# The first tile's softplus in four PSUM regions

## The diff under test

The first tile's raw steps go to four PSUM regions, one for each direction. Its `w` and its log go to slots 4 to 7 and 8 to 11 of the product buffer `prod`, which the loop fills later, in place of the two slots each of `t_w` and `t_l`. TensorE waits for VectorE's copies of C ahead of the steps; it adds four terms for all directions, then the fifth for all. ScalarE makes Abs, Relu, Exp and plus one direction by direction, then four logs, then four deltas. The main loop's calls get the slots as arguments and do what they did.

```diff
--- before.py
+++ after.py
@@ -387,6 +387,10 @@
         dA = [a.ps(f"dA{i}", [P, L]) for i in range(2)]
         states = a.ps("states", [P, L])
         ysum = a.ps("ysum", [P, L])
+
+        first = (ysum, states, dA[0], dA[1])
+        first_w = [prod[:, NK + k] for k in range(NK)]
+        first_l = [prod[:, 2 * NK + k] for k in range(NK)]
         loaded = [sems(f"scan_loaded{i}") for i in range(2)]
         a_loaded = [sems(f"scan_a_loaded{i}") for i in range(2)]
         b_loaded = [sems(f"scan_b_loaded{i}") for i in range(2)]
@@ -463,9 +467,9 @@
 
         @block.tensor
         def _(pe):
-            def halves(weights, moving, start, stop):
+            def halves(weights, moving, start, stop, out=ysum):
                 for h in range(NH):
-                    mm = pe.matmul(ysum[:, h * HF:(h + 1) * HF], weights, moving[:, h * HF:(h + 1) * HF], start=start,
+                    mm = pe.matmul(out[:, h * HF:(h + 1) * HF], weights, moving[:, h * HF:(h + 1) * HF], start=start,
                                    stop=stop, skip_group_check=True)
                 return mm
 
@@ -477,24 +481,24 @@
                                    skip_group_check=True)
                 return mm
 
-            def steps(k):
-                halves(wdt[:, k, :], xd, True, True).then_inc(dts_ready, 1)
-
-            def add_term(i, k, s):
+            def steps(k, out=ysum):
+                halves(wdt[:, k, :], xd, True, True, out).then_inc(dts_ready, 1)
+
+            def add_term(i, k, s, w, l, out=ysum):
 
 
                 if i == 0:
                     for h in range(NH):
-                        pe.matmul(ysum[:, h * HF:(h + 1) * HF], pick[:], ones[:], start=True, stop=False,
+                        pe.matmul(out[:, h * HF:(h + 1) * HF], pick[:], ones[:], start=True, stop=False,
                                   skip_group_check=True)
                 elif i == 1:
-                    halves(minus[:], t_w[:, k % 2], False, False)
+                    halves(minus[:], w, False, False, out)
                 elif i == 2:
-                    halves(ident[:], t_u[:, k], False, False)
+                    halves(ident[:], t_u[:, k], False, False, out)
                 elif i == 3:
-                    halves(ident[:], delta[:, s, k], False, False)
+                    halves(ident[:], delta[:, s, k], False, False, out)
                 else:
-                    halves(ident[:], t_l[:, k % 2], False, True).then_inc(summed, 1)
+                    halves(ident[:], l, False, True, out).then_inc(summed, 1)
 
             def add_product(n, last):
                 flipped(ysum, prod[:, n % PR], False, last).then_inc(p_done, 1)
@@ -510,17 +514,18 @@
                     mm = pe.transpose(dA[b][:, m * P:(m + 1) * P], prod[:, b, m * P:(m + 1) * P], ident[:])
             mm.then_inc(c_turned, 1)
             pe.wait_ge(steps_loaded, 32)
+            pe.wait_ge(c_ready, NB)
             for k in range(NK):
-                if k:
-                    pe.wait_ge(raw, k)
-                steps(k)
+                steps(k, first[k])
             for k in range(NK):
-                pe.wait_ge(raw, NK)
-                if k:
-                    pe.wait_ge(delta_ready, k)
+
+                pe.wait_ge(raw, k + 1)
+                pe.wait_ge(plus_one, k + 1)
+                for i in range(4):
+                    add_term(i, k, 0, first_w[k], first_l[k], first[k])
+            for k in range(NK):
                 pe.wait_ge(logged, k + 1)
-                for i in range(5):
-                    add_term(i, k, 0)
+                add_term(4, k, 0, first_w[k], first_l[k], first[k])
             pe.wait_ge(delta_ready, NK)
             with pe.Fori(0, TILES // 2) as pair:
                 for s in range(2):
@@ -558,7 +563,7 @@
                             elif term == 4:
                                 pe.wait_ge(logged, t * NK + (NK + k_next + 1))
                             if 0 <= term < 5:
-                                add_term(term, k_next, 1 - s)
+                                add_term(term, k_next, 1 - s, t_w[:, k_next % 2], t_l[:, k_next % 2])
                         if i == SKIP_AT:
                             pe.wait_ge(delta_ready, t * NK + 2 * NK)
                             pe.wait_ge(d_ready, t * 3 + (1 + 3))
@@ -575,23 +580,23 @@
                 act.wait_ge(a_made, count + 1)
                 act.activation(a_par[:, s], a_par[:, s], ACT.Identity, scale=-1.0).then_inc(a_made, 1)
 
-            def take_raw(k, s):
+            def take_raw(k, s, out=ysum):
                 bias = bd[:, s, k:k + 1]
-                src = turned(ysum[:]) if k % 2 else plain(ysum[:])
+                src = turned(out[:]) if k % 2 else plain(out[:])
                 act.activation(plain(t_u[:, k]), src, ACT.Abs, bias=bias)
                 act.activation(plain(delta[:, s, k]), src, ACT.Relu, bias=bias).then_inc(raw, 1)
 
             def decay(k):
                 act.activation(t_u[:, k], t_u[:, k], ACT.Exp, scale=-1.0).then_inc(decayed, 1)
 
-            def plus(k):
-                act.activation(t_w[:, k % 2], t_u[:, k], ACT.Identity, bias=1.0).then_inc(plus_one, 1)
-
-            def log(k):
-                act.activation(t_l[:, k % 2], t_w[:, k % 2], ACT.Ln).then_inc(logged, 1)
-
-            def take_delta(k, s):
-                act.activation(delta[:, s, k], ysum[:], ACT.Identity).then_inc(delta_ready, 1)
+            def plus(k, w):
+                act.activation(w, t_u[:, k], ACT.Identity, bias=1.0).then_inc(plus_one, 1)
+
+            def log(w, l):
+                act.activation(l, w, ACT.Ln).then_inc(logged, 1)
+
+            def take_delta(k, s, out=ysum):
+                act.activation(delta[:, s, k], out[:], ACT.Identity).then_inc(delta_ready, 1)
 
             def turn_back(o, i):
                 act.activation(plain(back[:, o % HC]), turned(dA[i % 2][:]), ACT.Identity).then_inc(turned_back, 1)
@@ -605,20 +610,17 @@
             make_a(0, 0)
             for k in range(NK):
                 act.wait_ge(dts_ready, k + 1)
-                take_raw(k, 0)
-            act.wait_ge(raw, NK)
+                take_raw(k, 0, first[k])
+                act.wait_ge(raw, k + 1)
+                decay(k)
+                act.wait_ge(decayed, k + 1)
+                plus(k, first_w[k])
             for k in range(NK):
-                decay(k)
+                act.wait_ge(plus_one, k + 1)
+                log(first_w[k], first_l[k])
             for k in range(NK):
-                if k >= 2:
-                    act.wait_ge(summed, k - 1)
-                act.wait_ge(decayed, k + 1)
-                plus(k)
-                act.wait_ge(plus_one, k + 1)
-                log(k)
                 act.wait_ge(summed, k + 1)
-                take_delta(k, 0)
-            act.wait_ge(c_ready, NB)
+                take_delta(k, 0, first[k])
             with act.Fori(0, TILES // 2) as pair:
                 for s in range(2):
                     t = pair * 2 + s
@@ -657,10 +659,10 @@
                             if i == PLUS_AT[k_next]:
                                 act.wait_ge(decayed, made + 1)
                                 act.wait_ge(summed, made - 1)
-                                plus(k_next)
+                                plus(k_next, t_w[:, k_next % 2])
                             if i == LOG_AT[k_next]:
                                 act.wait_ge(plus_one, made + 1)
-                                log(k_next)
+                                log(t_w[:, k_next % 2], t_l[:, k_next % 2])
                         if i == A_AT:
                             act.wait_ge(a_loaded[1 - s], pair * 16 + (16 * (s + 1)))
                             make_a(1 - s, t * 2 + 2)
```

## What the kernel has to compute

```python
x_dbl = jnp.einsum('bkdl,cd->bkcl', xs, x_proj_weight)        # xs: four orders of the image
dts = jnp.einsum('bkrl,kdr->bkdl', x_dbl[:, :, :R], dt_projs_weight)
delta = jax.nn.softplus(dts + dt_projs_bias[None, :, :, None])
A = -jnp.exp(A_logs).reshape(K, DI, N)
# _selective_scan, per step of 1024, for each of 16 states:
dA = jnp.exp(dt[..., None] * A)
h = dA * h + (dt * ut)[..., None] * bt[:, :, None, :]
y = jnp.sum(h * ct[:, :, None, :], axis=-1)
```

## The kernel as it stood

| what | before |
|---|---|
| time, median of 3 runs | 7913.14 us (7908.06 to 7916.74) |
| profiled execution | 7906.38 us, span 7904.6 us |
| PE / DVE / ACT / POOL busy, whole span | 81% / 72% / 57% / 54% |
| stretch 605 to 684 us: PE, DVE, ACT, POOL busy | 50.47, 0.00, 27.23, 16.13 us |
| the same stretch: granted clock of PE | 0.72 |
| first and last decay `dA` (line 636) start | 683.8 and 4794.3 us |
| VectorE's recurrences (line 711), x1536 | 1755.8 + 1744.2 us, 2286 and 2271 ns each |
| GpSimd's `g` (line 700), x1536 | 3590.1 us, 2379 ns each |

### Its profile

How to read it: one execution, slowest core, us unless ns; L and a number is a source line. 1 busy time by engine, 2 the same in 40 slices (tenths; PEclk the granted TensorE clock), 3 DMA queues, 4 the chain that set the end, 5 groups by cost and what they waited for, 6 DMA issues and landing times. The chain is left out here.

```text
span 7904.6 us, 82613 instructions
## 1 busy us (share of the span) xinstructions
PE 6386.9 (81%) x27562; PEld 3905.4 (49%) x27562; DVE 5696.3 (72%) x4670; ACT 4474.1 (57%) x4663; POOL 4240.3 (54%) x1818
## 2 busy tenths in 40 slices
PE   8996777777777777777777777989788889799998
PEld 3443555555556555555555554344344434345554
DVE  5545999999999999999999995411499489203551
ACT  1116777887777787777777773201388245003550
POOL 0005999999999999999999992200000068000000
PEclk9997898989998888899888998999899989899999
DMA  2111111111111111111111113101311100112112
GB/s 86 62 69 48 56 59 56 62 61 59 56 59 56 59 62 59 57 58 59 56 59 59 61 57 128 64 29 36 45 31 32 41 4 0 48 67 66 48 40 76
DMA packets 192734, 432.91 MB, mean 55 GB/s; under 512 B 70635, under 2 KB 75243, under 8 KB 192188
## 3 DMA queue, kind: packets, MB, share of 16 engines
q1 hardware_dynamic: 192396, 428.64, 16.8%
HBM read 341.15 MB, written 87.43 MB: 54 GB/s over the span
## 5 line engine op out<-in xcount | busy, mean ns | idle before, releaser
L700 POOL TENSOR_TENSOR scan_g<-scan_b_row,scan_dtu 128x1024 f32<-128x1024 f32 x1536 | 3590.1, 2379 | 273.8 <-PE scan_states L475 259.9
L636 ACT ACTIVATE scan_dA<-scan_delta,scan_a_par 128x1024 f32<-128x1024 f32 x1536 | 1711.2, 1118 | 321.4 <-DVE scan_g L711 297.3
L711 DVE TENSOR_TENSOR_SCAN scan_dA<-scan_dA,scan_g 128x1024 f32<-128x1024 f32 x768 | 1755.8, 2286 | 163.8 <-ACT scan_dA L636 162.1
L711 DVE TENSOR_TENSOR_SCAN scan_g<-scan_dA,scan_g 128x1024 f32<-128x1024 f32 x768 | 1744.2, 2271 | 92.0 <-ACT scan_dA L636 92.0
L475 PE MATMUL scan_states<-scan_ident,scan_g 128*128 128x128 f32 x6144 | 988.6, 314 | 948.6 <-DVE scan_prod L717 933.9
L475 PEld LDWEIGHTS scan_states<-scan_ident,scan_g 128*128 128x128 f32 x6144 | 826.4, 163 | 1163.3 <-issue 1123.0
L597 ACT ACTIVATE scan_back<-scan_dA 128x1024 f32<-128x1024 f32 x769 | 786.2, 1022 | 490.9 <-DVE scan_dA L711 479.7
L475 PE MATMUL scan_states<-scan_ident,scan_back 128*128 128x128 f32 x6144 | 918.1, 299 | 127.2 <-ACT scan_back L597 127.1
L475 PEld LDWEIGHTS scan_states<-scan_ident,scan_back 128*128 128x128 f32 x6144 | 805.2, 156 | 366.8 <-ACT scan_back L597 236.9
L690 POOL TENSOR_TENSOR scan_dtu<-scan_delta,scan_xc 128x1024 f32<-128x1024 f32 x96 | 252.3, 2628 | 671.6 <-ACT scan_delta L594 666.9
L1500 DVE TENSOR_REDUCE att_top<-att_ps_s 128x1 f32<-128x1024 f32 x320 | 390.8, 1221 | 245.1 <-PE att_ps_s L1401 211.4
(11 more groups left out here) (196 smaller groups left out, 8331.8 us busy)
## 6 DMA issues: line engine op xcount, KB each, us to landing
scan_b_row<-xdbl_dram SPq DMA_DIRECT2D x384, 512.0 KB, 3.6
scan_xc<-xc_dram SPq DMA_DIRECT2D x25, 512.0 KB, 3.1
y_dram<-scan_yt SPq DMA_DIRECT2D x25, 512.0 KB, 5.5
z_dram<-pin_zt SPq DMA_DIRECT2D x24, 512.0 KB, 2.7
xc_dram<-pin_xc SPq DMA_DIRECT2D x24, 512.0 KB, 4.0
out_y<-y_dram SPq DMA_DIRECT2D x4, 3072.0 KB, 10.6
out_z<-z_dram SPq DMA_DIRECT2D x4, 3072.0 KB, 11.8
proj_o<-o SPq DMA_DIRECT2D x8, 1536.0 KB, 6.6
```

Source lines behind the costliest of these rows:

```text
L636: act.activation(dA[i % 2][:], delta[:, s, k], ACT.Exp, scale=a_par[:, s, k * NS + n:k * NS + n + 1]).then_inc(exp_ready, 1)
L700: pool.tensor_tensor(turned(unit) if k % 2 else plain(unit), plain(b_row[:, n % 2]), plain(dtu[:, k]), ALU.mult).then_inc(g_ready, 1)
L711: v.tensor_tensor_scan(x if k % 2 else y, x, y, 0.0, ALU.mult, ALU.add).then_inc(scanned, 1)
```

## A guess before measuring

VectorE bounds the scan, which waits for the first deltas, so an earlier start passes on nearly whole. The last delta gains 36 us; after GpSimd's part 32 us are left at the fourth recurrence: 7880 us, likely 7866 to 7895.

## On the chip

About level: a run takes 0.4% less time than it did.

The changed kernel took 7880.03 us (median of 7 runs, 7869.18 to 7888.06), the kernel before 7909.28 us (median of 7 runs, 7902.32 to 7916.74): a ratio of 0.996, with a 95% interval of 0.9949 to 0.9972, that is 22 to 40 us of 7909. The medians are 29.25 us apart.

A forecast was written before the change was run, and what follows sets the result against it.

The forecast's parts named there:

- The mechanism: Before the first recurrence: four regions end ScalarE's and TensorE's waits direction by direction; last delta 36 us earlier.
- Who sets the pace after: First tile's stage: TensorE sets the pace after ScalarE's plus one; last delta near 646 us instead of 682.49 us.
- The term that was mis-sized: TensorE's first-tile raw steps: four step products at 3.06 us each, from about 603.7 to 616 us.
- its last line: Whole kernel: 7880 us, 0.42% less, likely 7866 to 7895 us; faster by over 0.2% has chance 0.90.
- What GpSimd gave back: After the first deltas: four dtu and four g take 20 us; fourth recurrence near 661 us, leaving 32 us gain.
- That the lag would not grow: Scan after the fourth recurrence: GpSimd's g, 2.3 us, is faster than the recurrence's share of 2.5 us.
- The other side: First tile: TensorE stays at lower clock, last delta near 675 us; GpSimd loses 10 us; about 7916 us.

## Review

### Why the prediction was right

The prediction was 7880 us, 33 us under the 7913 us measured until then; the changed kernel took 7880.03 us, 29.25 us under a kernel before of 7909.28 us. The mechanism was the one named, and the gain 3.9 us smaller than forecast. That the two times agree to 0.03 us is luck: the kernel before, too, came out 3.9 us lower in the larger set of runs.

**The cause.** The scan could not start before the first tile's four deltas, and these were held up by ScalarE and TensorE handing one PSUM region back and forth: ScalarE waited 50.6 us for TensorE in that stretch before the change and 14.9 us after it (the sum of its waits from the first raw step to the last delta). That is 35.7 us, and the first recurrence came 34.75 us earlier (counted from TensorE's first product). With the raw steps alone put side by side the fourth recurrence came 14.6 us earlier than before and the kernel took 7895.6 us; with the sums alone side by side it came 20.8 us earlier and the kernel took 7889.75 us, against 7915.87 us of the kernel before in the same set of runs. The whole change makes 29.8 us there. Neither half holds the gain alone. What the new order and the slots would give with one region throughout was not measured.

**Not the clock by itself.** After the change TensorE's terms ran at the higher clock, all but the first (1.00 from 620 to 649 us), while three of the four sums before began at the lower one and the other fell to it after 1 us. But with the old order kept and spare products in TensorE's pauses, three of four sums ran at the higher clock and the first recurrence came only 5.1 us earlier. An estimate of the clock's part: the four sums took 38.9 us before, from the first term to the delta, and would take 30.0 us at the 7.49 us that each of those three took; so some 9 us of the 34.75 us go with the clock, which stayed up through the terms once TensorE had no pause among them.

**Who sets the pace after.** The prediction held that ScalarE would be done with plus one near 625 us and that TensorE, working without a pause, would set the last delta: plus one ended at 624.9 us, and TensorE was idle for 0.22 us from its first step to its last log term. Four terms of four directions were put at 22.5 us and took 22.5 (618.44 to 640.98); the four log terms were put at 7 us and took 7.0.

**The term that was mis-sized.** The four step products were put at 12.2 us, 3.06 us each, from the first of them in the kernel before. In that one the clock rose (0.50 until 605 us, 0.91 in the next); the third and fourth before, at the lower clock throughout, had rows of 3.78 us each. The clock in the first (stretch, its length, PE busy, granted clock, DMA share, GB/s):

```profile
604.00:605.00 1.00, 1.00 (x2) 0.50 0.00 0
605.00:606.00 1.00, 0.88 (x2) 0.91 0.00 0
```

After the change the four, at the lower clock throughout, took 14.2 us (604.23 to the first term at 618.44). With the start 0.5 us later than the 603.7 us assumed, in an execution whose whole stage began 0.8 us later, the last delta was done at 649.1 us and not near 646 us. Besides, the forecast's own terms left a gain of 32 us, and its last line took 33.

**What GpSimd gave back.** Foreseen as 20 us of four dtu and four g in turn from the first delta on, with the fourth recurrence bound by GpSimd at 661 us; measured 20.3 us (644.00 to about 664.3) and 664.36 us, so the first-to-fourth interval grew from 7.7 to 12.65 us. With TensorE's log terms spread out so that the deltas came earlier one by one, the interval fell back to 7.70 us: the 5 us are GpSimd's. The Trainium skill, GPSIMD Engine Reference, section 3.1 (Elementwise — side-by-side cycle accounting), states some 2.6 cycles an element for a `tensor_tensor`, measured there on an add; with the 1.2 GHz of the page's section 1 (Specifications) that makes an estimate of 2.2 us for 1024 elements. The trace comes near it, with 2.35 us for the product in the plain layout, and has 2.85 to 2.88 us where the delta is read turned (rows and columns of the image exchanged).

**That the lag would not grow.** It did not: the lead of the changed kernel is 28.4 us at the fourth recurrence and 28.6 us at the first tile's `d_sum` (a small sum that VectorE makes once a tile), both counted from the start of the span, and from 760 to 4700 us the recurrences that waited for GpSimd lost 1.7 us before and 1.9 us after. The profiled executions' spans differ by 37.2 us, but 8.4 us of that is the loop, whose length varied by 13 us between kernels that share it, together with VectorE's wait for TensorE's sums (28.0 us in the shortest loop, 42.4 us in the longest).

**The other side.** The rival, 7916 us, had the clock stay low for all of TensorE's work and GpSimd lose 10 us. Neither happened: the clock stayed low for the steps and the start of the first term, which cost the 2 us above, and GpSimd's loss was 5 us.

### What to carry to other kernels

When two engines hand one buffer back and forth ahead of a loop, take the length of that stretch and what its busiest engine would need for its part from end to end, at the clock that it will get. The difference is what separate buffers can give: here 79.6 us from the first step to the last delta before, 44.8 us after with TensorE never waiting, and the first recurrence 34.75 us earlier. Look for memory that is free just then (here two regions and eight slots that the loop fills only later). Then ask who was working under the old waits: GpSimd had used them to get ahead, and lost 5 us of the gain when all its inputs came at once.

### What the runs showed of the hardware

In the changed kernel TensorE went from the transposes of C through four step products nearly without a pause (599.78 to 618.2 us, one gap of 0.80 us) and was granted 0.50 of its clock all the while; it rose to 1.00 only in the first term (0.85 from 619 to 620 us). The same steps in the same order were as slow in the kernel with only the raw steps side by side and in the one with the log terms spread (14.0 us in all three, from the start of the first to the end of the last), and there the clock rose later still, some 6 and 4 us into the terms. Behind the same transposes it could also rise sooner: with one region for the steps and the sums side by side it was up at the first step, which took 1.96 us, and in the kernel before it rose within the first step (3.06 us); in both it fell again within the second step. Why it stayed down in the other executions was not tested.

The loop of 24 tiles, the same instructions in every kernel here, took 3935.7 to 3948.9 us from its first `d_sum` to its last, and VectorE's wait in it for TensorE's sums in `states` 28.0 to 42.4 us; what made these waits differ was not tested. A change worth 5 us in this kernel needs the trace of its own stretch; the total of one run does not show it.
